# All 128x128 turns of the ODE and attention stages read and written as float32r

## The chip, the cores and the metric

The kernel runs on one core of a Trainium2 chip. The metric is the device time of one execution in microseconds (us), the median of several executions. TensorE is PE in the profile, its weight loads are PEld, VectorE is DVE, ScalarE is ACT, GpSimd is POOL, and SyncE, which issues most DMAs, is SP.

## The reference

Sixteen batches of 512 nodes with 128 features pass through a graph ODE and then through one masked attention layer of 4 heads with 32 columns each.

```python
h = jnp.maximum(_layernorm(x), 0.0)
# ODE: h = h @ fc_w.T + fc_b, then 8 steps of
#   f = alph * 0.5 * (adj @ h - h) + h @ w_eff - h + x0;  h = h + dt * f
x = x + _L0_gnn_ref(h, adj, ...)
h = jnp.maximum(_layernorm(x), 0.0)
# attention: qkv = h @ W; per head softmax(q k^T / sqrt(32) + mask(adj)) @ v
x = x + _L1_gnn_ref(h, W, adj)
```

## The kernel before, in words

**Setup** (the first 40 us) builds powers of the step matrix, so that the eight Euler steps become a few products. A large product in float32 is made as three float32r products of a high and a low part (`split3`, lines 95 to 97): high by high, high by low, low by high.

**The ODE stage** takes the 16 batches in 4 groups of 4. For each batch, `u_step` makes three things in PSUM: the turned input (k = 0, four 128x128 turns of `u0`, line 1279) and two products with powers of the matrix; `v_step` multiplies them with the weights in pieces of 384 columns; `z_step` and `y_step` apply the cube of the matrix to the whole group. `back` does the second norm's work for the group before: for each batch it turns `h2` (line 1351), makes q, k and v-transposed by `split3`, and turns v back (line 1355). It is written between the steps of the following group. The last group has its own `turn` (line 1371) and `tail` (`turn_v`, line 1382).

**The attention stage** takes one batch after the other. A batch has 16 tiles (4 blocks of rows by 4 heads). For each tile, PE makes 128x512 scores in one float32r product (line 1736); DVE subtracts the mask and takes the row's extreme into the ring `s_ring` (line 1678, a custom instruction); ACT takes the exponential in place and sums the row (line 1631, which shows as two instructions, ACTIVATE and ACTIVATION_READ_ACCUMULATOR); five tiles later PE turns the tile in four 128x128 pieces into one PSUM bank (`transposes`, line 1717); ACT or DVE copies the bank to `p_t` (8 tiles each per batch, lines 1617 and 1651). After tiles 8 and 14 PE multiplies the turned tiles of the batch before with v (line 1752, float32 in column tiles of 32). The result is copied (line 1627), turned by `turn_out` (line 1724) and scaled (line 1662). The last batch has shorter pieces (lines 1765 and 1792).

**What sets the order.** It is written out by hand: each engine runs its own list in program order, and semaphores tie the lists together. PE has three banks for scores (a score waits until DVE has read the one three tiles before) and four for turned tiles (a turn waits for the copy four tiles before, and for the exponential of its tile).

**A turn** is `pe.transpose(out, in_, ident)`: `in_` is the weight that PE loads, and the 128 columns of the identity stream through. In one bank there are four of them, one after the other. 192 of them stand in the ODE stage (64 of u0, 64 of h2, 64 of v) and 1088 in attention (1024 of tiles, 64 of outputs). The turns of setup (lines 88, 516 and 522) are float32 too.

Of the kernel before, what the change touches and what calls it, by code (L numbers as in the profile page):

```python
# [28 lines left out]
F32 = mybir.dt.float32  # L29
F32R = mybir.dt.float32r  # L30
# [46 lines left out]


def batch_of(ap, b):

    return ap[b:b + 1] if isinstance(b, int) else ap[bass.ds(b, 1)]
# [69 lines left out]
class FirstNorm:  # L151

    def __init__(self, sb, sem):
        self.x_ln = [sb(f"x_ln{i}", [128, T, D], F32) for i in range(2)]
        self.u0 = sb("u0", [128, GB, T, D], F32)
        self.u0_h = sb("u0_h", [128, GB, T, D])
        self.u0_l = sb("u0_l", [128, GB, T, D])
        eps = sb("eps", [128, 1], F32)  # L160
        self.norm = Norm(sb, sem, "ln1", eps)
        self.waits_met = self.norm.waits_met = sem("waits_met")
        self.eps_done = sem("eps_done")
        self.xl_in = [sem(f"xl_in{i}") for i in range(2)]
        self.u0_done, self.u0h_done, self.u0l_done = sem("u0_done"), sem("u0h_done"), sem("u0l_done")
        self.u_mm = sem("u_mm")
# [48 lines left out]
def setup_stage(nc, ctx, sem, x, adj, alpha, w, d, fcw, fcb, wqkv, keep, ln):  # L215
# [83 lines left out]
    def gpsimd(pool):  # L299
        pool.memset(ln.norm.eps[:, :], EPS).then_inc(ln.eps_done, 1)  # L300
        pool.memset(ident[:, :], 0.0).then_inc(ident_done, 1)
        pool.wait_ge(ident_done, 1)
        pool.affine_select(out=ident[:, :], in_=ident[:, :], compare_op=ALU.not_equal, fill=1.0,
                           base=0, pattern=[[-1, 128]], channel_multiplier=1).then_inc(ident_done, 1)
# [325 lines left out]
def ode_stage(nc, ctx, sem, x, adj, x1_dram, qk_dram, v_dram, keep, ln):  # L630
# [12 lines left out]
    qk = [sb(f"qk{i}", [128, 2, N], F32R) for i in range(2)]  # L643
    vt = [sb(f"vt{i}", [128, N]) for i in range(2)]
    v_nat = sb("v_nat", [128, N])

    z_h = sb("z_h", [128, T, GB, D], F32R)
    z_l = sb("z_l", [128, T, GB, D], F32R)
    h2 = sb("h2", [128, GB, T, D])
    ut = sb("ut", [128, 2 * 2 * 3, N], F32R)  # L650
    ut_h, ut_l = ([ut[:, 6 * i + 3 * part:6 * i + 3 * part + 3, :] for i in range(2)] for part in range(2))
    v = sb("v", [128, 3, T, GB, D])
    assert T * GB * D == 4 * N
    keep["s_ring"] = v[:, 1:3, :, :, :].rearrange("p a t b d -> p (a t) (b d)")

# [11 lines left out]

    ident = keep["ident"]
    waits_met = ln.waits_met
# [590 lines left out]
    def tensor(pe):  # L1260
        def u_step(g, b, prev):

            nb = GB * g + b
            if isinstance(g, int) and (g, b) == (0, 1):
                keep["tensor_g"](pe)
            for k in range(3):
                n = 3 * nb + k
                ps = u_bank(b, k)
                if isinstance(g, int) and (g, b) == (0, 0):
                    wait(pe, keep["powers"], 2 * T + k + 1)  # L1270

                if (b, k) == (0, 2):
                    wait(pe, v_add, T * nb)
                else:
                    wait(pe, ul_done, n - 2 if (b, k) == (1, 1) else n - 1)
                if k == 0:
                    wait(pe, u0_done, nb + 1)
                    for t in range(T):
                        mm = pe.transpose(ps[:, t * 128:(t + 1) * 128], u0[:, b, t, :], ident[:, :])
                else:  # L1280
                    wait(pe, u0l_done, nb + 1)
                    mm = split3(pe, ps[:, :], [((u0_h[:, b, m, :], u0_l[:, b, m, :]),
                                                (keep["pH"][k - 1][:, m, :], keep["pL"][k - 1][:, m, :]))
                                               for m in range(T)])
                mm.then_inc(u_mm, 1)
# [51 lines left out]
        def back(g, pair, lo, hi):  # L1337
            pr = 2 * g + pair
            for i, (kind, c) in list(enumerate(BACK))[lo:hi]:
# [7 lines left out]
                if kind == "t":  # L1347
                    b = 2 * pair + c
                    wait(pe, h2_done, GB * g + b + 1)
                    for t in range(T):  # L1350
                        mm = pe.transpose(ps[:, t * 128:(t + 1) * 128], h2[:, b, t, :], ident[:, :])
                elif kind == "v":
                    wait(pe, vt_done, 2 * pr + c + 1)
                    for t in range(T):
                        mm = pe.transpose(ps[:, t * 128:(t + 1) * 128], vt[c][:, t * 128:(t + 1) * 128], ident[:, :])
                else:
                    wait(pe, kl_done, len(SPLIT) * pr + c + 1)
                    at = {"q": 0, "k": D, "vt": 2 * D}[kind]
                    mm = split3(pe, ps[:, :], [((keep["wH"][:, at:at + D], keep["wL"][:, at:at + D]),
                                                (ht_h[c][:, :], ht_l[c][:, :]))])  # L1360
                mm.then_inc(k_mm, 1)

        def turn(t):
# [5 lines left out]
            for c in range(GB):  # L1369
                wait(pe, h2_done, GB * LAST + GB * t + c + 1)  # L1370
                pe.transpose(HT_BANKS[c][:, t * 128:(t + 1) * 128], h2[:, c, t, :], ident[:, :]).then_inc(tr_mm, 1)

        def tail():
# [5 lines left out]

            def turn_v(item, src):  # L1380
                for t in range(T):
                    mm = pe.transpose(tail_bank(item)[:, t * 128:(t + 1) * 128], src[:, t * 128:(t + 1) * 128], ident[:, :])
                mm.then_inc(k_mm, 1)
# [14 lines left out]
            def seq(item):  # L1398
# [5 lines left out]
                if item in LATE:  # L1404
                    c = BACK[item][1]
                    wait(pe, *tail_freed(VT[c]))
                    turn_v(item, vt[c])
                    return
                kind, c = item
                if kind == "v":  # L1410
                    wait(pe, *tail_freed(("vt", c)))
                    turn_v(item, vt[c % 2])
                else:
# [30 lines left out]
def attention_stage(nc, ctx, sem, x1_dram, qk_dram, v_dram, out, keep):  # L1444
# [32 lines left out]

    s_ring = keep["s_ring"]
    low = sb("low", [128, TILES])
# [3 lines left out]
    x1 = [sb(f"x1_{i}", [128, T * D]) for i in range(2)]  # L1483
    o_t = sb("o_t", [128, N])
    o_n = [sb(f"o_n{i}", [128, T * D]) for i in range(2)]
# [7 lines left out]

    ident = keep["ident"]
    waits_met = sem("waits_met2")
# [211 lines left out]
    def tensor(pe):  # L1707
        def transposes(n, b):
# [7 lines left out]
            for j in range(T):  # L1716
                mm = pe.transpose(ps_t[n % T_BANKS][:, j * 128:(j + 1) * 128],  # L1717
                                  s_ring[:, n % RING, j * 128:(j + 1) * 128], ident[:, :])
            mm.then_inc(t_mm, 1)

        def turn_out(c):
            wait(pe, o_copy, CREDIT + c + 1)
            for t in range(T):
                mm = pe.transpose(ps_n[:, t * 128:(t + 1) * 128], o_t[:, t * 128:(t + 1) * 128], ident[:, :])
            mm.then_inc(o_mm, 1)
# [44 lines left out]
        def tail():  # L1770
# [16 lines left out]
            for half in range(2):  # L1787
# [3 lines left out]
                for t in range(half * T // 2, (half + 1) * T // 2):  # L1791
                    mm = pe.transpose(last_bank[half][:, t * 128:(t + 1) * 128], o_t[:, t * 128:(t + 1) * 128], ident[:, :])
                mm.then_inc(last_turn, 1)
# [9 lines left out]
def graph_block(nc, x, adj, alpha, w, d, fcw, fcb, wqkv, out):  # L1803
# [4 lines left out]
    with ExitStack() as outer:  # L1808
        keep["ident"] = outer.enter_context(nc.sbuf_tensor("ident", [128, 128], F32))
        keep["pH"] = [outer.enter_context(nc.sbuf_tensor(f"pH{k}", [128, T, N], F32R)) for k in range(3)]  # L1810
# [11 lines left out]
        with ExitStack() as kept:  # L1822
# [4 lines left out]
            keep["g"] = sb("g", [128, T, 3 * D], F32)  # L1827
            ln = FirstNorm(sb, sem)
            with ExitStack() as ctx:
# [56 lines left out]
```

## Time and profile before

| | |
|---|---|
| median of 3 runs | 652.3 us (652.21 to 653.73) |
| span of the profiled execution, first to last instruction | 650.4 us |
| PE busy | 629.0 us (97%) |
| DVE busy | 476.7 us (73%) |
| ACT busy | 401.8 us (62%) |
| POOL busy | 128.5 us (20%) |
| mean granted TensorE clock | 0.997 |

The profile's span leaves 1.9 us of the median that lie around it. PE's busy share counts each matmul from its start to its modelled end, and these overlap, so it says that PE rarely pauses, not that it can't go faster. How long PE needs for an instruction is read from the distance between two starts (the pitch), not from its duration. The ODE stage ends, and attention begins, near 387 us.

### The profile page before, as it was taken

How to read it: one execution, taken by the hardware profiler on the slowest of the kernel's cores; microseconds unless marked ns; L12 is line 12 of the kernel's file. 1: busy time of each engine (PE TensorE's matmuls, PEld its weight loads, DVE VectorE, ACT ScalarE, POOL GpSimd, SP SyncE). 2: the span in 40 equal slices, each digit the busy share in tenths (PEclk: the TensorE clock that was granted, in tenths of full speed). 3: DMA queues.
4: the chain of work that ended last, by engine and by line, in shares of the span. 5: the costliest groups of instructions: out<-in, count | busy, mean ns of one | idle time of the engine just before them, and what ended most of it. 6: DMA issues, size and time to landing. Idle time of an engine off the chain costs nothing.

```text
span 650.4 us, 12992 instructions
## 1 busy us (share of the span) xinstructions
PE 629.0 (97%) x3743; PEld 497.7 (77%) x3743; DVE 476.7 (73%) x1339; ACT 401.8 (62%) x951; POOL 128.5 (20%) x122
## 2 busy tenths in 40 slices
PE   8999999999999998999999987999999999999997
PEld 6688987898778997888987756777776666677774
DVE  5766552578534777435652678999999999999995
ACT  6354321233542335413233679999999999999995
POOL 6332252023320134301133500000000110000000
PEclk9999999999999999999999998999999999999999
DMA  3010100311444012350117899688887888888830
GB/s 117 18 50 16 66 18 0 114 33 33 164 161 130 32 32 99 136 167 18 33 40 251 164 354 343 139 185 188 184 186 182 186 184 185 182 185 184 188 98 34
DMA packets 48803, 82.57 MB, mean 127 GB/s; under 512 B 5120, under 2 KB 13952, under 8 KB 48640
## 3 DMA queue, kind: packets, MB, share of 16 engines
q1 hardware_dynamic: 48336, 82.07, 47.2%
q8 instruction: 18, 0.29, 0.2%
q14 instruction: 17, 0.14, 0.1%
q10 hardware_dynamic: 432, 0.07, 0.1%
HBM read 52.76 MB, written 29.36 MB: 126 GB/s over the span
## 4 chain that ended last, share of the span: by engine, by line
ACT 26%; PE 24%; issue 9%; DVE 2%; ACTq 0%; DVEq 0%
ACT v L1631 17%; ACT p_t L1617 8%; PE ps_t L1717 3%; PE ps_z L1315 2%; PE ps_z L1310 2%; PE ps_z L1311 2%; PE ps_u L95 2%; PE ps_u L97 2%; PE ps_u L96 2%; PE ps_v L95 2%; PE ps_v L97 1%; PE ps_v L96 1%; PE ps_s L1736 1%; ACT o_t L1627 1%; PE ps_s L1765 1%
## 5 line engine op out<-in xcount | busy, mean ns | idle before, releaser
L1631 ACT ACTIVATE v<-v,low 128x512 f32<-128x512 f32 x256 | 183.3, 724 | 2.7 <-DVE low L1678 2.5
L1678 DVE CUSTOM_DVE_ANT_0 v<-ps_s,pL 128x512 f32<-128x512 f32 x256 | 167.2, 682 | 7.0 <-PE ps_s L1736 7.0
L1717 PE MATMUL ps_t<-ident,v 128*128 128x128 f32 x1024 | 155.2, 275 | 5.5 <-ACT p_t L1617 3.1
L1717 PEld LDWEIGHTS ps_t<-ident,v 128*128 128x128 f32 x1024 | 126.3, 141 | 27.3 <-ACT p_t L1617 5.2
L1736 PE MATMUL ps_s<-pL,pH 128*128 128x512 f32 x256 | 123.9, 485 | 1.2 <-DVE low L1678 0.8
L1651 DVE COPY p_t<-ps_t 128x512 f32<-128x512 f32 x128 | 87.9, 687 | 1.6 <-PE ps_t L1717 1.6
L1617 ACT ACTIVATE p_t<-ps_t 128x512 f32<-128x512 f32 x128 | 75.4, 589 | 2.9 <-PE ps_t L1717 2.9
L1736 PEld LDWEIGHTS ps_s<-pL,pH 128*128 128x128 f32 x256 | 48.8, 191 | 28.9 <-DVE low L1678 15.9
L1602 POOL TENSOR_TENSOR o_n<-o_n,x 128x512 f32<-128x512 f32 x15 | 19.3, 1288 | 257.0 <-DVE o_n L1662 257.0
L95 PE MATMUL ps_v<-rH,ut 128*128 128x384 f32 x192 | 65.2, 340 | 4.6 <-DVE v L1218 4.6
L97 PE MATMUL ps_v<-rH,ut 128*128 128x384 f32 x192 | 64.5, 336 | 0.0
L96 PE MATMUL ps_v<-rL,ut 128*128 128x384 f32 x192 | 64.5, 336 | 0.0
L970 ACT ACTIVATE ut<-ps_u 128x512 fp32r<-128x512 f32 x44 | 26.1, 594 | 61.6 <-PE ps_u L97 39.4
L1752 PE MATMUL ps_o<-p_t,v_sb 128*32 128x512 f32 x480 | 57.7, 598 | 0.0
L1218 DVE TENSOR_TENSOR v<-ps_v,g 128x384 f32<-128x384 f32 x64 | 35.5, 555 | 26.0 <-PE ps_v L97 25.0
L1631 ACT ACTIVATION_READ_ACCUMULATOR v<-v,low 128x1 f32 x256 | 51.7, 202 | 0.0
L938 POOL TENSOR_TENSOR v_l<-v,v_h 128x512 fp32r<-128x512 f32 x16 | 21.0, 1314 | 154.2 <-ACT v_h L1087 154.2
L1134 DVE TENSOR_TENSOR ut<-ps_u,ut 128x512 fp32r<-128x512 f32 x44 | 30.2, 687 | 28.7 <-ACT ut L970 28.6
L95 PE MATMUL ps_u<-pH,u_h 128*128 128x512 f32 x112 | 45.2, 403 | 0.0
L97 PE MATMUL ps_u<-pH,u_l 128*128 128x512 f32 x112 | 43.8, 391 | 0.0
L96 PE MATMUL ps_u<-pL,u_h 128*128 128x512 f32 x112 | 43.6, 390 | 0.0
L1087 ACT ACTIVATE v_h<-v 128x512 fp32r<-128x512 f32 x16 | 10.1, 633 | 52.6 <-DVE v L1218 52.6
(265 smaller groups left out, 1092.8 us busy)
## 6 DMA issues: line engine op xcount, KB each, us to landing
pH<-qk_dram SPq DMA_DIRECT2D x64, 256.0 KB, 6.8
pL<-qk_dram SPq DMA_DIRECT2D x64, 256.0 KB, 7.6
qk_dram<-qk SPq DMA_DIRECT2D x12, 512.0 KB, 3.3
x_ln<-in_x SPq DMA_DIRECT2D x16, 256.0 KB, 2.9
x_res<-in_x SPq DMA_DIRECT2D x16, 256.0 KB, 2.7
x_dram<-v SPq DMA_DIRECT2D x16, 256.0 KB, 3.1
v_sb<-v_dram SPq DMA_DIRECT2D x16, 256.0 KB, 9.3
x<-x_dram SPq DMA_DIRECT2D x16, 256.0 KB, 5.6
```

Source lines behind the costliest of these rows:

```text
L95: eng.matmul(psum, lh, rh, start=(first and n == 0), stop=False)
L96: eng.matmul(psum, lh, rl, start=False, stop=False)
L97: mm = eng.matmul(psum, ll, rh, start=False, stop=(last and n == len(pairs) - 1))
L1134: dve.tensor_tensor(ut_l[b % 2][:, k, :], u_bank(b, k)[:, :], ut_h[b % 2][:, k, :].bitcast(F32), ALU.subtract).then_inc(ul_done, 1)
L1218: dve.tensor_tensor(v[:, :, t, b, :], ps_v[t % 2][:, 0:3 * D].rearrange("p (j d) -> p j d", j=3), keep["g"][:, t, :].rearrange("p (j d) -> ...
L1617: act.activation(dst, src, ACT.Copy).then_inc(t_act, 1)
L1631: act.activation(s_ring[:, n % RING, :], s_ring[:, n % RING, :], ACT.Exp, bias=low[:, n:n + 1], scale=-1.0, accum_out=lsum[par][:, n:n + 1 ...
L1651: dve.tensor_copy(dst, src).then_inc(t_dve, 1)
L1678: dve.tensor_tensor_reduce(s_ring[:, n % RING, :], ps_s[S_BANK[n]][:, :], mask[:, n // HEADS, :], -SCALE, 3.0e38, ALU.add, ALU.min, low[:, ...
L1717: mm = pe.transpose(ps_t[n % T_BANKS][:, j * 128:(j + 1) * 128], s_ring[:, n % RING, j * 128:(j + 1) * 128], ident[:, :])
L1736: pe.matmul(ps_s[S_BANK[n]][:, :], q_st[par][:, h, it * 128:(it + 1) * 128], k_st[par][:, h, :], start=True, stop=True).then_inc(s_mm, 1)
L1752: mm = pe.matmul(ps_o[cols, :], v_sb[cp][:, j, cols], p_t[cp][:, hh, j, :], start=(j == 0), stop=(j == T - 1), tile_position=(0, HD * hh))
```

## The change

The operand, the identity and the output of every turn in the ODE and attention stages are named float32r in place of float32. The tile that is turned gets a second name: a float32r tensor is allocated and given back, and the float32 tensor of the same shape is put in the same place. The identity is allocated as float32r, written as that by GpSimd, and the turns of setup read it through a float32 name. The number of instructions, their order on every engine, the waits and the places in memory are as before.

```diff
+def twin(nc, ctx, name, shape):
+    with nc.sbuf_tensor(name + "_raw", shape, F32R) as raw:
+        pass
+    return ctx.enter_context(nc.sbuf_tensor(name, shape, F32)), raw
+
+def turned(pe, out, raw, ident):
+    return pe.transpose(out.bitcast(F32R), raw, ident[:, :])
...
-        pool.affine_select(out=ident[:, :], in_=ident[:, :], compare_op=ALU.not_equal, fill=1.0,
+        pool.affine_select(out=keep["ident_r"][:, :], in_=ident[:, :], compare_op=ALU.not_equal, fill=1.0,
...
-                        mm = pe.transpose(ps[:, t * 128:(t + 1) * 128], u0[:, b, t, :], ident[:, :])
+                        mm = turned(pe, ps[:, t * 128:(t + 1) * 128], ln.u0_raw[:, b, t, :], ident_r)
...
-                        mm = pe.transpose(ps[:, t * 128:(t + 1) * 128], h2[:, b, t, :], ident[:, :])
+                        mm = turned(pe, ps[:, t * 128:(t + 1) * 128], h2_raw[:, b, t, :], ident_r)
...
-                        mm = pe.transpose(ps[:, t * 128:(t + 1) * 128], vt[c][:, t * 128:(t + 1) * 128], ident[:, :])
+                        mm = turned(pe, ps[:, t * 128:(t + 1) * 128], vt_raw[c][:, t * 128:(t + 1) * 128], ident_r)
...
-                mm = pe.transpose(ps_t[n % T_BANKS][:, j * 128:(j + 1) * 128],
-                                  s_ring[:, n % RING, j * 128:(j + 1) * 128], ident[:, :])
+                mm = turned(pe, ps_t[n % T_BANKS][:, j * 128:(j + 1) * 128],
+                            s_raw[:, n % RING, j * 128:(j + 1) * 128], ident_r)
...
-                mm = pe.transpose(ps_n[:, t * 128:(t + 1) * 128], o_t[:, t * 128:(t + 1) * 128], ident[:, :])
+                mm = turned(pe, ps_n[:, t * 128:(t + 1) * 128], o_raw[:, t * 128:(t + 1) * 128], ident_r)
...
-        keep["ident"] = outer.enter_context(nc.sbuf_tensor("ident", [128, 128], F32))
+        keep["ident_r"] = outer.enter_context(nc.sbuf_tensor("ident", [128, 128], F32R))
+        keep["ident"] = keep["ident_r"][:, :].bitcast(F32)
```

## Rows read from the trace of the kernel before

**Rows 1.** Busy time by stretch: PE, PEld, DVE, ACT, POOL, then clock, DMA share, GB/s.
```profile
60.00:130.00 70.00, 68.64 (x336) 59.29 (x335) 32.91 (x99) 18.29 (x34) 20.44 (x16) 1.00 0.14 46
400.00:405.00 5.00, 2.89 (x12) 2.55 (x13) 3.00 (x8) 4.43 (x12) 0.00 (x0) 0.72 1.00 261
500.00:600.00 100.00, 99.19 (x744) 70.06 (x742) 98.22 (x269) 99.94 (x261) 9.03 (x7) 1.00 0.83 185
```

**Rows 2.** PE's longest wait in total before 366.6 us: us, times, longest.
```profile
PE ps_v L95 <- DVE v L1218: 4.6, 3, 2.0
```

**Rows 3.** One line of turns: duration ns min/median/max, first and last start.
```profile
L1279 PE MATMUL ps_u<-ident,u x64: 270/272/273, 41.5 to 317.3; 128*128 128x128 f32 x64
```

**Rows 4.** Timeline of PE in the ODE stage: start us, us, instruction.
```profile
139.72 0.34 PE L96 MATMUL ps_v<-rL,ut 128*128 128x384 f32 x1
...
145.61 0.34 PE L97 MATMUL ps_v<-rH,ut 128*128 128x384 f32 x1
145.79 0.60 PE L1279 MATMUL ps_u<-ident,u 128*128 128x128 f32 x4
...
146.92 0.40 PE L95 MATMUL ps_u<-pH,u_h 128*128 128x512 f32 x1
...
151.49 0.39 PE L97 MATMUL ps_u<-pH,u_l 128*128 128x512 f32 x1
```

**Rows 5.** Weight loads by line and form: busy us, mean ns | idle before.
```profile
L1717 PEld LDWEIGHTS ps_t<-ident,v 128*128 128x128 f32 x1024 | 126.3, 141 | 27.3 <-ACT p_t L1617 5.2 <-ACT v L1631 4.0 <-issue 2.4
L96 PEld LDWEIGHTS ps_v<-rL,ut 128*128 128x128 f32 x192 | 36.1, 188 | 0.4
L1752 PEld LDWEIGHTS ps_o<-p_t,v_sb 128*32 128x32 f32 x480 | 12.5, 109 | 23.0 <-issue 23.0
```

**Rows 6.** Timeline of ACT in one steady attention batch: start us, us, instruction.
```profile
541.36 0.72 ACT L1631 ACTIVATE v<-v,low 128x512 f32<-128x512 f32 x1
...
542.07 0.72 ACT L1631 ACTIVATE v<-v,low 128x512 f32<-128x512 f32 x1
...
544.18 0.59 ACT L1617 ACTIVATE p_t<-ps_t 128x512 f32<-128x512 f32 x1
544.66 0.59 ACT L1627 ACTIVATE o_t<-ps_o 128x512 f32<-128x512 f32 x1
...
551.42 0.21 ACT L1631 ACTIVATION_READ_ACCUMULATOR v<-v,low 128x1 f32 x1
551.65 0.72 ACT L1631 ACTIVATE v<-v,low 128x512 f32<-128x512 f32 x1
```

**Rows 7.** DVE's one wait from 440 to 640 us: us in total, times, longest.
```profile
DVE v L1678 <- PE ps_s L1736: 3.9, 13, 0.3
```

**Rows 8.** Timeline of PE in the same batch.
```profile
541.67 1.92 PE L1752 MATMUL ps_o<-p_t,v_sb 128*32 128x512 f32 x16
...
545.24 0.48 PE L1736 MATMUL ps_s<-pL,pH 128*128 128x512 f32 x1
...
545.91 0.48 PE L1736 MATMUL ps_s<-pL,pH 128*128 128x512 f32 x1
...
546.58 0.48 PE L1736 MATMUL ps_s<-pL,pH 128*128 128x512 f32 x1
...
547.68 0.48 PE L1736 MATMUL ps_s<-pL,pH 128*128 128x512 f32 x1
...
550.46 0.50 PE L1736 MATMUL ps_s<-pL,pH 128*128 128x512 f32 x1
...
553.18 0.51 PE L1736 MATMUL ps_s<-pL,pH 128*128 128x512 f32 x1
...
557.41 1.50 PE L1752 MATMUL ps_o<-p_t,v_sb 128*32 128x512 f32 x12
```

**Rows 9.** Timeline of PE at attention's second batch; in brackets the idle time before.
```profile
402.11 1.01 PE L1717 MATMUL ps_t<-ident,v 128*128 128x128 f32 x4 [2.21 <-ACT p_t L1617]
```

**Rows 10.** Timeline of ACT near the end.
```profile
642.47 0.60 ACT L1617 ACTIVATE p_t<-ps_t 128x512 f32<-128x512 f32 x1 [1.60 <-PE ps_t L1717]
```

More of the change, by code:

```diff
@@ L151, with __init__ @@
 class FirstNorm:
-    def __init__(self, sb, sem):
+    def __init__(self, nc, ctx, sb, sem):
         self.x_ln = [sb(f"x_ln{i}", [128, T, D], F32) for i in range(2)]
-        self.u0 = sb("u0", [128, GB, T, D], F32)
+        self.u0, self.u0_raw = twin(nc, ctx, "u0", [128, GB, T, D])
         self.u0_h = sb("u0_h", [128, GB, T, D])
@@ L643, in ode_stage @@
     qk = [sb(f"qk{i}", [128, 2, N], F32R) for i in range(2)]
-    vt = [sb(f"vt{i}", [128, N]) for i in range(2)]
+    vt, vt_raw = zip(*(twin(nc, ctx, f"vt{i}", [128, N]) for i in range(2)))
     v_nat = sb("v_nat", [128, N])
@@ L648, in ode_stage @@
     z_l = sb("z_l", [128, T, GB, D], F32R)
-    h2 = sb("h2", [128, GB, T, D])
+    h2, h2_raw = twin(nc, ctx, "h2", [128, GB, T, D])
     ut = sb("ut", [128, 2 * 2 * 3, N], F32R)
     ut_h, ut_l = ([ut[:, 6 * i + 3 * part:6 * i + 3 * part + 3, :] for i in range(2)] for part in range(2))
-    v = sb("v", [128, 3, T, GB, D])
+    v, v_raw = twin(nc, ctx, "v", [128, 3, T, GB, D])
     assert T * GB * D == 4 * N
-    keep["s_ring"] = v[:, 1:3, :, :, :].rearrange("p a t b d -> p (a t) (b d)")
+    keep["s_ring"], keep["s_raw"] = (tile[:, 1:3, :, :, :].rearrange("p a t b d -> p (a t) (b d)") for tile in (v, v_raw))
     stat_all = sb("stat_all", [128, GB * T, 6])
@@ L666, in ode_stage @@
     ps_k = [bank(f"ps_k{i}") for i in range(2)]
-    ident = keep["ident"]
+    ident_r = keep["ident_r"]
     waits_met = ln.waits_met
@@ L1370, in turn @@
                 wait(pe, h2_done, GB * LAST + GB * t + c + 1)
-                pe.transpose(HT_BANKS[c][:, t * 128:(t + 1) * 128], h2[:, c, t, :], ident[:, :]).then_inc(tr_mm, 1)
+                turned(pe, HT_BANKS[c][:, t * 128:(t + 1) * 128], h2_raw[:, c, t, :], ident_r).then_inc(tr_mm, 1)
         def tail():
@@ L1378, in make, with turn_v @@
                                        (high, low))]).then_inc(k_mm, 1)
-            def turn_v(item, src):
+            def turn_v(item, raw):
                 for t in range(T):
-                    mm = pe.transpose(tail_bank(item)[:, t * 128:(t + 1) * 128], src[:, t * 128:(t + 1) * 128], ident[:, :])
+                    mm = turned(pe, tail_bank(item)[:, t * 128:(t + 1) * 128], raw[:, t * 128:(t + 1) * 128], ident_r)
                 mm.then_inc(k_mm, 1)
@@ L1406, in seq @@
                     wait(pe, *tail_freed(VT[c]))
-                    turn_v(item, vt[c])
+                    turn_v(item, vt_raw[c])
                     return
@@ L1411, in seq @@
                     wait(pe, *tail_freed(("vt", c)))
-                    turn_v(item, vt[c % 2])
+                    turn_v(item, vt_raw[c % 2])
                 else:
@@ L1476, in attention_stage @@
     mask, q_st, k_st = keep["pL"][1][:, :, :].bitcast(F32), keep["q_st"], keep["k_st"]
-    s_ring = keep["s_ring"]
+    s_ring, s_raw = keep["s_ring"], keep["s_raw"]
     low = sb("low", [128, TILES])
@@ L1483, in attention_stage @@
     x1 = [sb(f"x1_{i}", [128, T * D]) for i in range(2)]
-    o_t = sb("o_t", [128, N])
+    o_t, o_raw = twin(nc, ctx, "o_t", [128, N])
     o_n = [sb(f"o_n{i}", [128, T * D]) for i in range(2)]
@@ L1492, in attention_stage @@
     last_bank = [ps_s[1], ps_o]
-    ident = keep["ident"]
+    ident_r = keep["ident_r"]
     waits_met = sem("waits_met2")
@@ L1791, in tail @@
                 for t in range(half * T // 2, (half + 1) * T // 2):
-                    mm = pe.transpose(last_bank[half][:, t * 128:(t + 1) * 128], o_t[:, t * 128:(t + 1) * 128], ident[:, :])
+                    mm = turned(pe, last_bank[half][:, t * 128:(t + 1) * 128], o_raw[:, t * 128:(t + 1) * 128], ident_r)
                 mm.then_inc(last_turn, 1)
@@ L1827, in graph_block @@
             keep["g"] = sb("g", [128, T, 3 * D], F32)
-            ln = FirstNorm(sb, sem)
+            ln = FirstNorm(nc, kept, sb, sem)
             with ExitStack() as ctx:
```

## The prediction, made before the changed kernel was run

> **What bounds the kernel now.** I read the busy time by stretch first [rows 1]. Two stages stand out. Up to 366.6 us (the ODE stage) PE is busy nearly all the time while DVE is busy about half of it and ACT less: 68.64, 32.91 and 18.29 of 70 us in the stretch shown. The table of waits says the same: of all the time before 366.6 us, PE's longest sum of waits for one thing is 4.6 us [rows 2]. So this stage is as long as PE's list, and what is taken from PE there comes off the time. In attention three engines are full at once: in 100 us PE is busy 99.19, DVE 98.22 and ACT 99.94 [rows 1]. Which of them is the limit is not to be had from the shares. I add up one batch from the timelines, by pitches.
>
> ACT: an exponential with its sum takes 542.07 - 541.36 = 0.71 us (0.705 over several), a copy 544.66 - 544.18 = 0.48 [rows 6]. A batch has 16 of the first and 9 of the second: 16 x 0.705 + 9 x 0.477 = 15.57 us. The batch as it runs takes 557.41 - 541.67 = 15.74 us [rows 8]. So ACT has 0.17 us of slack per batch, and the timeline shows where most of it sits: the read of a sum starts 0.61 us after its exponential and is followed by the next one after 0.09 us (0.705 together), but behind the read at 551.42 the exponential starts only at 551.65 [rows 6], 0.14 us late.
>
> PE: a tile (one score product and four turns) takes 545.91 - 545.24 = 0.67 us, and so does the next [rows 8]. The product with v adds 553.18 - 550.46 - 0.67 = 2.05 us, twice per batch, and the turn of the output 547.68 - 546.58 - 0.67 = 0.43 us. 16 x 0.67 + 2 x 2.05 + 0.43 = 15.25 us. PE has 0.49 us of slack per batch, 3%.
>
> DVE waits 0.30 us per batch for a score that PE makes only after a block with v (13 such waits from 440 to 640 us, one in a batch [rows 7]). Its own work is then at most 15.74 - 0.30 = 15.44 us. The three loads are 15.57, 15.44 and 15.25: ACT sets the floor, and the 0.17 us above it come from PE being late to DVE and DVE to ACT.
>
> **The change part by part.** No instruction, wait or place is added or moved. GpSimd's write of the identity is the same instruction with another name for its output; it happens once, at the start. All that can change is the time of a turn on PE, and what follows from it.
>
> *A turn now.* Four u0 turns last 0.60 us from first start to last end [rows 4], and one lasts 0.272 [rows 3], so the pitch is (0.60 - 0.272)/3 = 0.109 us. At the granted clock of 1.00 [rows 1], which is 2.4 GHz, 128 columns at one per cycle would be 0.053 us; the turn takes twice that. For float32r the trace has only wider products: from 139.72 to 145.61 us there are 34 intervals of 384 columns, 0.173 us each; from 146.92 to 151.49 there are 20 of 512, 0.2285 us [rows 4]. So float32r streams one column per cycle with 0.013 to 0.015 us on top.
>
> *A turn in float32r.* Nothing in the trace shows it. The lower end is one column per cycle: 0.053 + 0.003 = 0.056 us, or 0.067 with what the float32r rows have on top. The upper end of the ordinary cases is the 0.109 of now: the 32 bits that a turn must carry through unchanged may need two cycles in either type. No row decides between them. I take the middle of 0.056 and 0.109, 0.082 us, a saving of s = 0.027 us per turn, and carry s = 0.042 (pitch 0.067) and 0.053 (pitch 0.056) for the range.
>
> *ODE stage up to 366.6 us.* 64 turns of u0, 48 of h2, 40 of v and the first 4 of the last group's `turn`: 156. PE is the bound, so 156 x 0.027 = 4.2 us (6.6 and 8.3 for the other two). The waits of rows 2 stand behind blocks without turns and stay as they are.
>
> *From 366.6 to 387 us* are 36 more turns, in a stretch in which PE and ACT wait for each other by turns. About half of the turns lie in PE's unbroken runs: 18 x 0.027 = 0.5 us; nothing if ACT hides all of it.
>
> *Attention's first batches.* ACT runs through the first batch without a pause. At 402.11 us PE resumes after 2.21 us of waiting [rows 9] and the clock of that 5 us stretch is 0.72 on average [rows 1]; until about 409.8 us PE then works off its arrears while ACT and DVE wait for it. 8 tiles x 4 turns = 32 turns, some of them at 1.2 GHz, where a turn costs twice as much: 32 x 0.027 = 0.9, of which ACT's own work allows about 0.8 us.
>
> *Attention steady.* After the arrears, from about 409.8 us on, there are 14 batches of this kind. A batch has 68 turns, so PE's list goes from 15.25 to 15.25 - 68 x 0.027 = 13.4 us. That is all hidden behind ACT's 15.57 except for the 0.17 us of slack: PE reaches the block with v earlier, the score behind it is there in time, DVE's 0.30 us wait closes, ACT's 0.14 us follows. 14 x 0.14 = 1.9 us (at most 14 x 0.17 = 2.4; nothing if the wait is only moved). What is late next is ACT itself.
>
> *The end.* In its last 10 us PE makes 24 turns of tiles and few scores, and ACT stands idle for 1.60 us in wait of one [rows 10]: 24 x 0.027 = 0.6 us, less some for the copies, 0.4.
>
> Sum: 4.2 + 0.5 + 0.8 + 1.9 + 0.4 = 7.8 us. Against the span of 650.4 that is 642.6; with the 1.9 us that lie around the span by the median, 644.5. I round to 644.8, as some of the ODE turns will meet a wait. With s = 0.042 the sum is 6.6 + 0.8 + 1.2 + 2.1 + 0.7 = 11.4 us (640.9 by the median); with s = 0.053 it is 8.3 + 0.9 + 1.4 + 2.2 + 1.0 = 13.8 us (638.5).
>
> **The rivals.** *One column per cycle.* The float32r rows speak for it (0.173 us for 384 columns), and that the weight load of a turn is short (141 ns against 188 for a float32r product's [rows 5]), so that it needn't be in the way. Against it: those rows round, and a turn has to keep all bits. 638.5 to 642.
>
> *Nothing gained, because the weight load becomes the bound.* In products the load lasts 109 ns for 32 columns of weights (float32) and 188 for 128 (float32r) [rows 5]: (188 - 109)/96 = 0.82 ns per column, 105 ns for 128. The load of a float32 turn is shorter by 47 ns. If a turn named float32r is loaded the way a float32r product is, a new one can't start sooner than each 0.105 us, whatever streams, and the saving is 0.004 us or less per turn: 0.6 us in the ODE stage and perhaps 1 in attention, 651 to 652.6. The Trainium skill says this for any load (TensorE: Matmul & The Clock Gate, section LDWEIGHTS): columns divided by 1.2 GHz, 107 ns for 128. By that rule no turn could come faster than now and the time would stay at 652; rows 5 agree with it for products, and for turns the 141 ns row is too short for it.
>
> *Slower.* The place is the handing over from load to stream. If a float32r turn is loaded like a product and its load isn't hidden behind the stream of the turn before, since that stream is now so short, the two add up: 0.105 + 0.053 = 0.158 us, 0.049 more than now. The ODE stage grows by 156 x 0.049 = 7.6 us, its tail by about 1, and each steady batch by 68 x 0.049 - 0.32 = 3.0 us, since PE has only 0.32 us below ACT's 15.57; 15 of them give 45 us, in all about 706 us. It decides from a pitch of 0.109 + 0.32/68 = 0.114 us on: above that PE is the bound of attention. For it speaks that the trace has no float32r instruction under 384 columns; against it, that all loads seen here are hidden behind the stream before, in turns too.
>
> A lower clock is no rival of its own. PE would be busy for 13.4 of 15.6 us per batch, in gaps of a few tenths; the clock fell in this trace behind a gap of 2.21 us [rows 9], in the stretch from 400 to 405 us in which PE was busy for 2.89 of 5 us [rows 1].
>
> **How the numbers follow.** The forecast (pitch 0.069 to 0.098 us) gets 0.46; one column per cycle (0.053 to 0.068) 0.26; nothing gained (0.099 to 0.114) 0.15; slower 0.12; something else 0.01. 644.8 is the forecast's. The range leaves out the slower case, which is far away, and the last corner of the full rate: 639.0 to 652.6. A difference of 0.3% (2 us) is about what a measurement of this kernel can tell from none: 650.3 and 654.3 are the bounds. Faster 0.73, same 0.15, slower 0.12.
>
> **What would show it.** In the timeline of the ODE stage, four u0 turns should last about 0.25 + 3 x 0.082 = 0.50 us from first start to last end; 0.60 means nothing gained, under 0.45 the full rate, over 0.7 the slower case. The weight load of a turn should stay at 141 ns; 188 speaks for the second or third rival. The start of attention should come 4 to 5 us earlier, the steady batch take 15.6 us, DVE's 0.30 us wait for L1736 be gone and ACT be the one engine without a pause. If batches stay at 15.74 us, the small wait was only moved. The forecast is wrong above all if the pitch of the turn is not between its two ends, since every term but the steady one is proportional to it.

## The result, and the profile after

The changed kernel takes 648.06 us (median of four, 646.72 to 649.38) against 653.01 us before (652.21 to 653.86): a ratio of 0.992 with a 95% interval of 0.9905 to 0.9936. The forecast was 644.8 us from 652.3. The profiled execution has a span of 645.6 us, 4.8 us under the 650.4 of before; the prediction's sum for the same difference was 7.8.

The turns all stand in one line now (the helper `turned`, line 89), and other lines are 13 further down. The timeline of PE at the place of [rows 4]:

```profile
145.01 0.34 PE L110 MATMUL ps_v<-rH,ut 128*128 128x384 f32 x1
145.19 0.45 PE L89 MATMUL ps_u<-ident,u_raw 128*128 128x128 f32 x4
145.48 0.46 PE L108 MATMUL ps_u<-pH,u_h 128*128 128x512 f32 x1
145.78 0.40 PE L109 MATMUL ps_u<-pL,u_h 128*128 128x512 f32 x1
```

From the first turn to the second product behind the turns it is 145.78 - 145.19 = 0.59 us. The trace of before has there

```profile
145.79 0.60 PE L1279 MATMUL ps_u<-ident,u 128*128 128x128 f32 x4
146.14 0.48 PE L95 MATMUL ps_u<-pH,u_h 128*128 128x512 f32 x1
146.46 0.40 PE L96 MATMUL ps_u<-pL,u_h 128*128 128x512 f32 x1
```

which is 0.67 us. Four turns gained 0.08 us, 20 ns each. The starts within a group are not a good measure alone: the first turns of a group follow each other after some 60 ns and the next product then starts 85 ns after the last turn in place of 28, so I take whole groups. Eight turns in a row save 0.165 to 0.185 us. All in all s is 19 to 23 ns, where the forecast had 27. The sign that the prediction named would have misled: four u0 turns were to last 0.50 us from first start to last end, and under 0.45 was to mean the full rate. They last 0.45, and yet the group gains no more than 0.08 us.

The weight load of a turn, by line, answers to [rows 5]: 141 ns as before.

```profile
L89 PEld LDWEIGHTS ps_t<-ident,v_raw 128*128 128x128 f32 x1024 | 112.6, 141 | 44.0 <-ACT p_t L1630 10.6 <-DVE p_t L1664 8.3 <-ACT v L1644 7.2
L89 PE MATMUL ps_u<-ident,u_raw 128*128 128x128 f32 x64 | 7.3, 238 | 0.0
```

The steady batch, in PE's timeline (compare [rows 8]):

```profile
537.81 1.92 PE L1765 MATMUL ps_o<-p_t,v_sb 128*32 128x512 f32 x16
...
551.45 0.47 PE L1749 MATMUL ps_s<-pL,pH 128*128 128x512 f32 x1
...
552.04 0.47 PE L1749 MATMUL ps_s<-pL,pH 128*128 128x512 f32 x1
...
553.43 1.06 PE L1765 MATMUL ps_o<-p_t,v_sb 128*32 128x512 f32 x8
```

It takes 553.43 - 537.81 = 15.62 us (15.74 before), and a tile in PE's unbroken runs 0.59 us (0.67 before). The waits from 440 to 640 us show who waits now:

```profile
PE ps_t L89 <- ACT p_t L1630: 8.1, 13, 0.9
...
DVE p_t L1664 <- PE ps_t L89: 1.5, 2, 1.0
DVE v L1691 <- issue: 1.3, 8, 0.2
```

The thirteen waits of 0.3 us of DVE for a score [rows 7] are gone (one of 0.2 us is left); in their place PE waits once per batch for ACT. In the busy time by stretch ACT stands at 100.00 of 100 us:

```profile
200.00:260.00 60.00, 57.80 (x295) 51.90 (x294) 43.47 (x139) 22.80 (x44) 14.51 (x12) 0.97 0.22 73
385.00:390.00 5.00, 3.87 (x15) 2.39 (x16) 4.55 (x13) 2.87 (x8) 0.00 (x0) 0.82 1.03 413
...
400.00:405.00 5.00, 4.33 (x26) 3.64 (x27) 4.71 (x13) 4.94 (x14) 0.00 (x0) 0.69 0.93 200
500.00:600.00 100.00, 95.41 (x745) 62.58 (x745) 98.92 (x269) 100.00 (x264) 9.03 (x7) 1.00 0.83 187
```

The same rows show something that the sum doesn't have: the granted clock is below 1 in three places, where before it was so in one. (A further low stretch begins 1.4 us before the end of the span.) Near 248 us PE waits 2.20 us for DVE, and the products behind are spaced at half rate (0.32 us for 384 columns, 0.173 elsewhere):

```profile
245.80 0.34 PE L110 MATMUL ps_v<-rH,ut 128*128 128x384 f32 x1
248.34 0.69 PE L108 MATMUL ps_v<-rH,ut 128*128 128x384 f32 x1 [2.20 <-DVE v L1231]
248.82 0.52 PE L109 MATMUL ps_v<-rL,ut 128*128 128x384 f32 x1
249.14 0.52 PE L110 MATMUL ps_v<-rH,ut 128*128 128x384 f32 x1
```

At the same place before, the wait was 2.04 us and the clock stayed:

```profile
247.37 0.34 PE L97 MATMUL ps_v<-rH,ut 128*128 128x384 f32 x1
249.75 0.45 PE L95 MATMUL ps_v<-rH,ut 128*128 128x384 f32 x1 [2.04 <-DVE v L1218]
250.03 0.34 PE L96 MATMUL ps_v<-rL,ut 128*128 128x384 f32 x1
```

The two low stretches of attention's first batches, from 388.2 and 401.9 us on, stand behind other pauses: the first behind several short ones (one of 1.43 us that ends at 373.41, and the three below), the second behind one of 1.62 us.

```profile
380.93 0.51 PE L89 MATMUL ps_k<-ident,vt_raw 128*128 128x128 f32 x4 [0.96 <-ACT vt L1047]
385.45 0.50 PE L89 MATMUL ps_k<-ident,vt_raw 128*128 128x128 f32 x4 [0.78 <-ACT vt L1047]
387.45 2.02 PE L1749 MATMUL ps_s<-pL,pH 128*128 128x512 f32 x3 [0.51 <-DVE low L1691]
...
400.67 0.50 PE L89 MATMUL ps_t<-ident,v_raw 128*128 128x128 f32 x4 [1.62 <-ACT p_t L1630]
```

And a pause need not have a fall behind it. The one in front of this product is as long as the one at 248 us, and the clock behind it stays at 1.00:

```profile
163.47 0.44 PE L108 MATMUL ps_v<-rH,ut 128*128 128x384 f32 x1 [2.20 <-DVE v L1231]
```

**Where the 4.8 us come from**, by the start of the same instruction in both traces. The 12th group of u0 turns is 1.3 us earlier than before (230.06 against 231.38), the 13th, behind the fall of the clock, only 0.3 (286.42 against 286.74). Attention's first score is 1.4 us earlier, its first product with v 2.4 (407.29 against 409.70), the same product of the last batch 4.3 (625.73 against 630.01), the end 4.8.

### The profile page after: what moved, and what is told of

Its sections match the earlier page's. It is cut to its first block, busy times and chain, and to the rows that moved or that the text cites. A ratio compares the mean times of both kernels' runs of the same rounds, so it can differ in the third digit from the quotient of the medians.

```text
span 645.6 us, 12992 instructions
## 1 busy us (share of the span) xinstructions
PE 614.6 (95%) x3743; PEld 476.7 (74%) x3743; DVE 476.7 (74%) x1339; ACT 400.3 (62%) x951; POOL 128.5 (20%) x122
## 4 chain that ended last, share of the span: by engine, by line
ACT 29%; PE 22%; issue 8%; DVE 2%; ACTq 0%; DVEq 0%
ACT v L1644 19%; ACT p_t L1630 8%; PE ps_z L1323 2%; PE ps_z L1328 2%; PE ps_z L1324 2%; PE ps_u L108 2%; PE ps_v L108 2%; PE ps_u L109 2%; PE ps_u L110 2%; PE ps_v L110 2%; PE ps_v L109 1%; PE ps_t L89 1%; PE ps_s L1749 1%; PE ps_k L89 1%; ACT o_t L1640 1%
## 5 line engine op out<-in xcount | busy, mean ns | idle before, releaser
L89 PEld LDWEIGHTS ps_t<-ident,v_raw 128*128 128x128 f32 x1024 | 112.6, 141 | 44.0 <-ACT p_t L1630 10.6
L89 PE MATMUL ps_t<-ident,v_raw 128*128 128x128 f32 x1024 | 122.1, 243 | 13.1 <-ACT p_t L1630 10.6
L1749 PE MATMUL ps_s<-pL,pH 128*128 128x512 f32 x256 | 122.6, 480 | 2.2 <-DVE low L1691 1.1
L1630 ACT ACTIVATE p_t<-ps_t 128x512 f32<-128x512 f32 x128 | 76.8, 600 | 1.4 <-PE ps_t L89 1.2
L1644 ACT ACTIVATION_READ_ACCUMULATOR v<-v,low 128x1 f32 x256 | 54.6, 213 | 0.0
```

Source lines behind the costliest of these rows:

```text
L89: return pe.transpose(out.bitcast(F32R), raw, ident[:, :])
L1630: act.activation(dst, src, ACT.Copy).then_inc(t_act, 1)
L1644: act.activation(s_ring[:, n % RING, :], s_ring[:, n % RING, :], ACT.Exp, bias=low[:, n:n + 1], scale=-1.0, accum_out=lsum[par][:, n:n + 1 ...
L1749: pe.matmul(ps_s[S_BANK[n]][:, :], q_st[par][:, h, it * 128:(it + 1) * 128], k_st[par][:, h, :], start=True, stop=True).then_inc(s_mm, 1)
```

## The experiments

My theory after the result: a float32r turn saves 20 ns wherever PE is the bound; 1.2 to 1.7 us of that are given back at each additional fall of the clock; in attention the gain ends where ACT is full. The rivals: the ODE turns are hidden by other waits; attention only moved; the falls cost nothing. What sets the turn's pitch was open too.

### What sets the pitch of a turn

```diff
         keep_warm(pe, ps_c[:, 2, :], ident, 4)
+        for form in (turn_f32, turn_f32r, product_f32r, turn_few_weights, turn_few_streamed):
+            for _ in range(24):
+                form(pe, ps_c[:, 2, :], ident, keep["ident_r"])
...
+def turn_few_weights(pe, bank, ident, ident_r):
+    pe.transpose(bank[0:32, 0:128].bitcast(F32R), ident_r[:, 0:32], ident_r[:, :])
+
+def turn_few_streamed(pe, bank, ident, ident_r):
+    pe.transpose(bank[:, 0:32].bitcast(F32R), ident_r[0:32, :], ident_r[0:32, 0:32])
```

> In setup, near 10 us, five rows of 24 instructions each are put on TensorE between two steps: float32 turns of the identity, float32r turns, float32r products of 128 columns, float32r turns with 32 columns of weights, and float32r turns with 32 streamed columns. The changed kernel's long runs of float32r turns have a pitch of 85 ns, against 109 in float32. If the stream sets it (one and a half cycles per column), 32 columns of weights leave it at 85 ns and 32 streamed columns bring it far down. If the weight load sets it, 32 columns of weights bring it down to 60 or less, and 32 streamed columns leave it near 85. The product tests the prediction's rival of a load like that of products: 105 to 110 ns there. The time itself goes up by about 10 us and tells nothing.

The five rows in PE's timeline (start, length of all 24), in the order of the list:

```profile
10.66 2.78 PE L105 MATMUL ps_c<-ident 128*128 128x128 f32 x24
13.20 2.26 PE L109 MATMUL ps_c<-ident 128*128 128x128 f32 x24
15.30 2.86 PE L113 MATMUL ps_c<-ident 128*128 128x128 f32 x24
18.00 1.60 PE L117 MATMUL ps_c<-ident 128*32 128x128 f32 x24
19.54 2.17 PE L121 MATMUL ps_c<-ident 32*128 32x32 f32 x24
```

With the duration of one taken off each row's length (0.273, 0.252, 0.274, 0.222, 0.230 us) and the rest divided by 23, the pitches are 109, 87, 112, 60 and 84 ns. The float32r turn with 32 streamed columns (and 32 rows of weights, but all 128 columns of them) is as slow as with 128; with 32 columns of weights it falls to 60. So the weight load is the bound of the float32r turn, at 84 to 87 ns, and the stream would allow 60. I take the float32r product's 112 ns for its load too, as that load is the longer one; a product with fewer weights was not run, so this is not shown. The loads of the second, third and fourth row:

```profile
L109 PEld LDWEIGHTS ps_c<-ident x24: 138/142/144, 13.2 to 15.2; 128*128 128x128 f32 x24
```
```profile
L113 PEld LDWEIGHTS ps_c<-ident x24: 186/192/192, 15.3 to 17.8; 128*128 128x128 f32 x24
```
```profile
L117 PEld LDWEIGHTS ps_c<-ident x24: 93/95/96, 18.0 to 19.3; 128*32 128x32 f32 x24
```

The bound by one and a half cycles per streamed column, which I had held for the likelier one, is out: 32 columns would have come far under 84.

### Each stage alone

The ODE stage alone (attention's three calls of `turned` put back; one of them is shown):

```diff
-                mm = turned(pe, ps_t[n % T_BANKS][:, j * 128:(j + 1) * 128],
-                            s_raw[:, n % RING, j * 128:(j + 1) * 128], ident_r)
+                mm = pe.transpose(ps_t[n % T_BANKS][:, j * 128:(j + 1) * 128],
+                                  s_ring[:, n % RING, j * 128:(j + 1) * 128], keep["ident"][:, :])
```

> Float32r turns in the ODE stage alone, attention's are float32 as before. Theory (20 ns per turn come through wherever TensorE is the bound, and each additional fall of the clock to 1.2 GHz takes 1.7 us back): attention starts 156 x 0.020 = 3 us earlier if the clock doesn't fall in the ODE stage, 1.3 us if it falls once; the batches of attention stay at 15.74 us; total 2 to 3 us under before. Rival (the ODE turns are hidden, the 1.4 us at the start of attention are all that is there): about 1.4 us under before in runs without a fall too.

649.38 us (648.13 to 650.12) against 653.77 us before, 0.9939 (0.9923 to 0.9956). In the profiled run the clock doesn't fall in the ODE stage, and attention starts 2.6 us earlier than before:

```profile
384.83 0.93 PE L1749 MATMUL ps_s<-pL,pH 128*128 128x512 f32 x3 [0.22 <-issue]
```

(387.46 before, 386.02 in the changed kernel). The 13th group of u0 turns starts at 285.03 us, 1.4 us before the changed kernel's, which had the fall. So the ODE turns do come through, and the fall in that stage takes 1.2 to 1.4 us of them back. The steady batch stays at 15.73 us.

The total fell by more than the 2 to 3 us expected: 4.4 us by the medians, 3.5 by the profiled spans. The spans tell where: between attention's first score and its first product with v, where this kernel has its float32 turns as before, 21.33 us pass (384.83 to 406.16) in place of 22.24 (387.46 to 409.70). So 0.9 us was gained there without a changed turn. In the kernel before, PE's pause of 2.21 us and the one low clock lie in this stretch; here the pause is 1.46 us, and the clock is low earlier, behind 387.7 us.

Attention alone (the five calls of the ODE stage put back; one of them is shown):

```diff
-                        mm = turned(pe, ps[:, t * 128:(t + 1) * 128], ln.u0_raw[:, b, t, :], ident_r)
+                        mm = pe.transpose(ps[:, t * 128:(t + 1) * 128], u0[:, b, t, :], keep["ident"][:, :])
```

> Float32r turns in attention alone, the ODE stage is as before. Theory: the start of attention stays at 387.5 us, the steady batch is 15.63 in place of 15.74 us, and the stage gains 3.3 us (1.0 in its first two batches, 1.5 in 14 steady ones, 0.5 at the end), less if the clock falls once more near its start. Rival (what attention gained came from an earlier start only): within 0.5 us of before.

650.43 us (648.86 to 652.14) against 653.77, 0.9961 (0.9946 to 0.9977). Its profiled span is 646.9 us, 3.5 us under before, with attention's start 0.2 us earlier; the steady batch takes 15.62 us. That attention gained only from its earlier start is out. The two parts, 3.5 us each in the profiled runs, don't add up to the 4.8 of the whole, and 2.2 us are to be explained. 0.9 of them is the stretch between the first score and the first product with v, which gains that much in either part and only 1.0 in the whole. 1.2 is the fall at 248 us, which neither part has.

### Filling the pauses

If the falls come from PE's pauses, work in the pauses should hold the clock, though it adds instructions. `fill` makes small products (or, in the second kernel, float32r turns) of the identity into a bank that is free there; nobody reads them.

```diff
+                if b == GB - 1 and t == 2 and not (isinstance(g, int) and g == 0):
+                    fill(pe, ps_u[0], ident_r, 14)
                 wait(pe, v_add, T * nb + t - 1)
...
+                if isinstance(b, int) and ((b, n) == (1, 0) or (b == 0 and n in (3, 4))):
+                    wait(pe, *keep["bank_free"][S_BANKS + T_BANKS])
+                    fill(pe, ps_o, ident_r, 12 if b else 3)
```

> The changed kernel with small products on the identity, whose result nobody reads, in three kinds of pauses of TensorE: 14 in the 2 us wait of each group's last v step, 3 and 3 in the first batch of attention, 12 behind the first score of its second batch. Theory (the clock falls because of these pauses, each fall takes up to 1.7 us): no fall of the clock at 248, 388 and 402 us, granted clock above 0.995, time 2 to 4 us under the changed kernel, about 644.5. Rival (the falls cost nothing, since ACT and DVE are as slow; the lost ODE gain is a wait elsewhere): clock higher and time unchanged or, by the added work, 0.5 to 1 us longer.

646.47 us (646.30 to 646.91), 0.9894 of before in the same rounds (0.9877 to 0.9912): 1.6 us under the changed kernel's 648.06 though it does more work. The mean clock is 0.996 to 1.000 in its runs (0.991 to 0.997 in the changed kernel's), and the spread between runs has shrunk from 2.7 us to 0.6. In its profiled run the fall at 248 us and the one at 402 us are gone, and one at 387.1 us is there, behind the short pauses ahead of attention, which no run fills. By the mean clock two of its four runs have one such fall (0.996), and their spans are 0.3 to 0.6 us longer than the other two's. The expected 644.5 us is not reached, in part for a reason that the last run of this section shows.

With turns in place of products (18, 4 and 4, 15):

> As the run with products in the pauses, but with float32r turns of the identity in them (18 in the pause of each group's last v step, 4 and 4 in attention's first batch, 15 behind the first score of the second). If a turn counts as activity for the clock as a product does: granted clock 0.996 to 1.0 and 646.3 to 646.9 us, as there. If turns don't count: the clock falls behind the pauses as in the changed kernel (0.991 to 0.997), 646.7 to 649.4 us.

646.46 us (646.30 to 646.81), and the clock is 1.000 in all four runs. Turns hold the clock at least as well as products. The pause at 248 us:

```profile
246.23 0.34 PE L115 MATMUL ps_v<-rH,ut 128*128 128x384 f32 x1
246.41 1.67 PE L89 MATMUL ps_u<-ident 128*128 128x128 f32 x18
248.78 0.45 PE L113 MATMUL ps_v<-rH,ut 128*128 128x384 f32 x1 [0.70 <-DVE v L1236]
```

Only the ODE stage's pauses filled, with products (the second `if` left out):

> The changed kernel with 14 small products on the identity in the 2 us pause of each group's last v step, and none in attention. Theory: no fall of the clock before attention, so attention starts near 385 us (in the changed kernel's profiled run 386.0 with one fall); falls at 388 and 402 us stay; median 1 to 1.7 us under the changed kernel, near 646.8. Rival (the fill in attention did it): as the changed kernel, 648.

647.42 us (646.79 to 648.22), clock 0.991 to 0.997; attention starts at 385.61 us, two falls in attention (393.5 and 400.3 us) stay. Against the changed kernel's 648.06 (646.72 to 649.38) this is 0.6 us, less than the 1 to 1.7 expected, and the runs of the two overlap: by the times alone the filling of the ODE stage is not told from none. Against the filling of both places (646.47) it is 1.0 us longer, so attention's pauses do count.

The kernel before, with nothing but its pauses filled (14, 3 and 3, 12 float32 turns):

> The kernel before with 14 float32 turns of the identity in the pause of each group's last v step, 3 and 3 in attention's first batch and 12 behind the first score of the second: nothing of the change, only the pauses filled. Runs of before come in two kinds, 650.2 us of span at a mean clock of 0.997 (one fall of the clock) and 651.7 to 652.2 at 0.994 (two). Theory (the falls behind pauses make the difference): clock 0.997 to 1.0 in all runs, 649.5 to 650.5 of span, so a median of 651.5 to 652.3; the change itself, filled kernel against filled kernel, is then worth 5 to 5.5 us. Rival (the two kinds have another cause): still two kinds, 1.6 us apart.

651.78 us in eleven runs that all lie between 651.64 and 651.97, clock 0.999 to 1.000; the kernel before beside it had spans of 650.2 to 650.7 us at 0.996 to 0.997 in six runs and of 651.6 to 651.9 at 0.993 to 0.995 in nine. So the two kinds of runs of the kernel before are one fall or two. With filled pauses on both sides the change is worth 651.78 - 646.46 = 5.3 us by the medians (taken in different rounds) and 649.7 - 644.8 = 4.9 us by the profiled spans. Of the 4.9, 2.3 lie ahead of attention's first score (387.93 against 385.64 us), 0.3 between that and the first product with v (409.00 against 406.46), 1.8 in the 14 steady batches and 0.5 at the end. (The filled changed kernel ran 0.3 us late already in setup.)

The changed kernel again in the same rounds:

> The changed kernel once more, in the same rounds as the one before with filled pauses. The known runs of it have spans of 644.7 us at clock 0.997 and of 645.6 to 647.3 at 0.991. Theory: the same two kinds, in the median near 648, with 1.7 us or a little less for each fall (a fall in attention's first batch, where ACT is the bound, costs less than one in the ODE stage).

647.91 us (647.60 to 649.47), 0.9919 of before (0.9905 to 0.9932). Its spans are 645.6 to 645.8 us at 0.991 to 0.994, 646.5 at 0.991 and 647.5 at 0.988. The result repeats; but at one and the same mean clock the spans differ by 0.8 us, so it seems to matter where a fall comes. The profiled run, the one with 647.5, has one fall more than the profiled run of the result, near 165 us behind the first pause of 2.20 us, and starts attention 1.9 us later (387.97 against 386.02), 0.1 of it from setup.

In the changed kernel the pause of the last group is short:

```profile
333.24 0.44 PE L108 MATMUL ps_v<-rH,ut 128*128 128x384 f32 x1 [0.70 <-DVE v L1231]
```

18 turns fill 1.5 us and so should cost 0.8. Without them:

```diff
-                if b == GB - 1 and t == 2 and not (isinstance(g, int) and g == 0):
+                if b == GB - 1 and t == 2 and not isinstance(g, int):
```

> The changed kernel with the pauses filled with turns as before, except the pause of the last group: there it is 0.70 us long (2.20 us in the other two groups) and 18 turns took 1.5 us. Theory: without them attention starts 0.7 to 0.8 us earlier, the clock stays at 0.997 to 1.0, and the time is 645.7 us, the shortest of all. Rival (the fill of the last group is needed to hold the clock through the end of the ODE stage): a fall comes back near 383 us, 646.5 to 647.5 us.

645.96 us (645.87 to 646.03), 0.9893 of before (0.9874 to 0.9913), clock 0.996 to 1.000 (1.000 in the profiled run), attention's first score at 384.80 us where the run with all three pauses filled has 385.64. This is the shortest of all kernels that I ran, 2.1 us under the changed one and 6.7 under the one before in the same rounds (652.70). Its two runs at 0.996 take 645.91 and 646.03 us, the two at 1.000 645.87 and 646.01: the fall that they have costs nothing that can be seen.

### How full PE is in attention

The slower rival stood on PE's load of 15.25 us per batch. The kernel before with one more turn per tile:

```diff
-            for j in range(T):
+            for j in [0] + list(range(T)):
                 mm = pe.transpose(ps_t[n % T_BANKS][:, j * 128:(j + 1) * 128],
```

> The kernel before with one more float32 turn per tile in attention. Theory (TensorE's load per batch is 15.25 us, ACT's floor 15.63): 15.25 + 16 x 0.109 = 17.0 us a batch in place of 15.74, 14 x 1.26 = 17.6 us and 1 to 2 more at both ends, about 672. This tests the size of TensorE's slack on which the prediction's slower rival stood. Rival (TensorE is busy on paper only, its true slack per batch is 1.7 us or more): under 655.

671.71 us (670.08 to 673.41), 1.0278 (1.0254 to 1.0303). Two like blocks in PE's timeline, one batch apart:

```profile
553.43 1.92 PE L1752 MATMUL ps_o<-p_t,v_sb 128*32 128x512 f32 x16
...
570.45 1.06 PE L1752 MATMUL ps_o<-p_t,v_sb 128*32 128x512 f32 x8
```

17.02 us per batch; 15.25 + 16 x 0.109 had given 17.0. The changed kernel with two more turns per tile:

```diff
-            for j in range(T):
+            for j in [0] * 2 + list(range(T)):
                 mm = turned(pe, ps_t[n % T_BANKS][:, j * 128:(j + 1) * 128],
```

> The changed kernel with two more float32r turns per tile in attention (the first turn of a tile is made three times). Theory (a turn in a longer run costs 85 ns, TensorE's own load per batch is now about 16 x 0.595 + 2 x 2.03 + 0.34 = 13.9 us under ACT's 15.63): the load becomes 13.9 + 32 x 0.085 = 16.6 us, the batch 16.6 us in place of 15.63, the total 14 to 16 us over the changed kernel, about 663. Rival (the added turns cost 60 ns as the first ones of a group do): 15.8 us a batch, about 651. Rival (TensorE's load is not the sum of its pitches): unchanged.

663.15 us (662.15 to 665.99), 1.0154 (1.0126 to 1.0182), with the same score of successive batches 16.56 us apart (534.39, 550.97, 567.51) where 16.6 was expected. With the 32 added turns at 85 ns, PE's load in the changed kernel is 16.56 - 2.72 = 13.8 us (13.9 by the sum of pitches that was expected), and it has 1.8 us of room under ACT's 15.62.

## Why the prediction was right, and where it missed

The measured 648.06 us is 3.3 us above the forecast of 644.8. The profiled spans differ by 4.8 us where the sum had 7.8, and the difference lies in the ODE stage; the other terms agree in size, two of them in part by luck.

**The bound of each stage: right.** PE is the bound of the ODE stage (its turns alone bring attention's start forward by 2.6 us), and ACT is the floor of attention. PE's load was right to 0.03 us, as the run with one more turn shows (17.02 - 16 x 0.109 = 15.28). ACT's floor was put a little too low: an exponential with its sum takes 0.706 us and a copy 0.478, which gives 15.60, and the batch with ACT full takes 15.62.

**The saving per turn: of the right kind, too large.** 27 ns were forecast, 20 came. That was a middle between two ends and no reading, and the argument beside it was false: that the load of 141 ns "needn't be in the way". It is the bound, at 84 to 87 ns. The rival that named the load had the mechanism and the wrong price, 105 ns, taken from products; the turn's load is shorter. By the rule of the Trainium skill that I quoted (TensorE: Matmul & The Clock Gate, section LDWEIGHTS; by its division an estimate of 107 ns for 128 columns) no turn could have come more than 2 ns faster. The product's 112 ns agrees with it, the turn's 85 ns does not, and the measurement decides. The slower rival fell: in no row of these runs do load and stream add up.

**The ODE term: the step that failed.** 4.2 + 0.5 us were forecast up to the start of attention, and 1.4 came. 156 x 0.020 = 3.1 and 18 x 0.020 = 0.4 is what the turns are worth. Of this about 0.5 us went into the three waits for DVE behind the last v step of a group, which I had said "stay as they are": eight turns stand ahead of each in PE's list, and DVE doesn't come sooner; their sum rose from 4.6 us [rows 2] to 5.1. 1.2 to 1.4 us went into the fall of the clock at 248 us. That leaves 1.6 to 1.8 where 1.4 came; the rest is no more than 2 ns per turn. The prediction's sentence that the waits "stand behind blocks without turns" was too narrow a reading: in the trace before, eight turns of h2 start at 157.96 us, shortly ahead of the wait that ends at 164.15.

**The clock: wrongly struck off.** The prediction said that a lower clock was no rival of its own, since the share of PE's busy time stays high in a steady batch. That held for the steady batches. But the pauses of 2.04 us in the ODE stage were there in the trace, and a faster PE makes them longer (2.20 us). Filling them and those of attention's first batches gives back 1.6 to 2.1 us. What is shown is that the falls at 248 and 402 us go when the pauses ahead of them are filled, and that the time goes down with them. The fall near 388 us is another matter: it stands behind pauses of 0.5 to 1.4 us that every kernel here has and no run fills, and it comes in some runs and not in others, with the filling (387.1 us in one profiled run) as without. Nor are the falls worth the same: one in the ODE stage cost 1.2 to 1.8 us, the one that a filled kernel still has in some runs at most 0.6. Why a given run has one fall or three is not settled, as the kernel before has runs with one and with two.

**Attention: the floor right, the sizes in part by luck.** First batches: 0.8 forecast, 1.0 came. But the forecast went by 32 faster turns, and the run with the changed turns in the ODE stage alone gains 0.9 there without one of them, while with filled pauses on both sides the stretch gains 0.3. Filling the pauses of the kernel before, with nothing of the change, takes 1.2 us from it (22.24 to 21.07). So most of the 1.0 is owed to PE's pause and the clock there, not to the turns' own time. Steady: 1.9 forecast, 1.9 came (4.28 - 2.41), but in other portions: 0.5 in the first of the 14 batches and 0.11 in each of the others, where 0.14 in each was forecast. End: 0.4 forecast, 0.5 came. The 0.30 us wait of DVE is gone, as was said, and that it closes down to ACT's floor is what the prediction's mechanism said.

| part | forecast, us | measured, us | with pauses filled on both sides, us |
|---|---|---|---|
| up to attention's first score | 4.7 | 1.4 | 2.3 |
| from there to the first product with v | 0.8 | 1.0 | 0.3 |
| 14 steady batches | 1.9 | 1.9 | 1.8 |
| the end | 0.4 | 0.5 | 0.5 |

## What to carry to other kernels

Where a short TensorE instruction gets faster, ask whether its stream or its weight load is the longer one, and measure both with rows of one form each before the price is set. A saving on an engine that is full shows in the time only up to the engine next to it: add up one batch by pitches, as the floor of 15.6 us and the load of 15.25 us held to within 0.05 us. And look at TensorE's pauses before a clock of nearly 1 is taken for granted: behind the pauses of 2.2 us here the clock fell in some runs, and one fall cost 1.2 to 1.8 us where TensorE was the bound. Turns of the identity into a free bank, no longer than the pause, held it.

## What the runs showed of the hardware

- A float32 turn of 128x128 has a pitch of 109 ns, which is two cycles of 2.4 GHz per column. Since its load lasts as long as the float32r turn's (141 ns) and that one allows 84 to 87 ns, I take the stream for its bound. A float32r turn has 84 to 87 ns in long rows, bound by the load of 128 columns of weights; with 32 columns of weights it is 60 ns.
- A float32r product with 128 streamed columns has 112 ns, no better than the float32 turn; its load takes 192 ns against the turn's 142.
- The clock fell to half behind pauses of TensorE of 1.6 to 2.2 us and near 388 us behind several of 0.5 to 1.4 us, not in every run, at a cost of 1.2 to 1.8 us in the ODE stage and of 0 to 0.6 us where the filled kernels still had one. With float32r turns in the pauses it was 1.000 in four of four runs, with float32 turns in the kernel before 0.999 to 1.000 in eleven of eleven, and with products 0.996 to 1.000 in four.
- ACT's instructions last a little longer in the changed kernel (an exponential 736 ns in the mean against 724), with the same distance from start to start. The duration alone would have read as a slower engine.
